# Eight-core transformer pair: last group's powers and values by token halves, roots per tile before the second attention, router ahead of a unit 0 in rounded parts

**Trace summary.** One profiled execution on the slowest core, in us unless ns is written; L12 is line 12 of the kernel. 1 busy time (PEld: TensorE's weight loads), 2 busy tenths in 40 slices (PEclk: granted clock), 3 DMA queues, 4 the chain that ended last, 5 costly groups with the idle time before them and its releaser, 6 DMA issues.

```text
span 89.7 us, 1662 instructions; the slowest of 8 cores (89.3 to 89.7 us)
## 1 busy us (share of the span) xinstructions
PE 78.0 (87%) x598; PEld 61.5 (69%) x598; DVE 60.9 (68%) x180; ACT 52.9 (59%) x87; POOL 42.4 (47%) x53
## 2 busy tenths in 40 slices
PE   4999999998898979973899858799999999999900
PEld 3558896577656647753664327399999999999900
DVE  2375584977766999995992764568676556376670
ACT  5157476776474999999999931664333323333610
POOL 6500304050099989999819940009499990000000
PEclk9999999999999655799999999999999999999996
DMA  1689999999600000000000000000000000000002
GB/s 28 148 245 279 269 357 334 342 328 380 247 16 4 0 0 7 0 0 0 0 0 0 0 7 0 0 0 4 0 0 7 0 0 4 0 0 0 0 0 58
DMA packets 2246, 6.88 MB, mean 77 GB/s; under 512 B 381, under 2 KB 1021, under 8 KB 2110
## 3 DMA queue, kind: packets, MB, share of 16 engines
q1 hardware_dynamic: 2094, 6.71, 23.7%
q10 hardware_dynamic: 144, 0.07, 0.3%
HBM read 6.65 MB, written 0.13 MB: 76 GB/s over the span
## 4 chain that ended last, share of the span: by engine, by line
PE 55%; ACT 26%; DVE 13%; issue 3%; DVEq 0%
PE bank L1072 11%; PE bank L801 8%; ACT sb_w L467 8%; ACT sb_w L484 7%; PE bank L1034 6%; PE bank L1036 6%; PE bank L1035 6%; ACT sb_w L489 5%; PE bank L804 3%; DVE sb_stats L525 2%; DVE sb_z L605 1%; ACT L492 1%; PE bank L974 1%; PE bank L941 1%; PE bank L1049 1%
## 5 line engine op out<-in xcount | busy, mean ns | idle before, releaser
L801 PE MATMUL bank<-sb_idle_high 128*128 128x256 bf16 x140 | 20.9, 300 | 3.9 <-ACT sb_w L484 2.3
L801 PEld LDWEIGHTS bank<-sb_idle_high 128*128 128x128 bf16 x140 | 14.5, 108 | 8.4 <-ACT sb_w L484 2.9
L514 ACT ACTIVATE sb_silu<-bank 128x256 f32<-128x256 f32 x22 | 8.5, 385 | 16.4 <-PE bank L1036 16.3
L371 POOL TENSOR_TENSOR sb_gu_low<-sb_gu_raw,sb_gu_high 128x512 fp32r<-128x512 f32 x11 | 14.1, 1280 | 0.8
L1034 PE MATMUL bank<-sb_x_high,sb_gu_high 128*128 128x256 f32 x42 | 13.5, 321 | 0.0
L1072 PE MATMUL bank<-sb_down_raw,sb_h 128*128 128x128 f32 (+1 forms) x88 | 13.2, 274 | 0.0
L775 DVE TENSOR_TENSOR sb_h<-bank,sb_silu 128x256 f32<-128x256 f32 (+2 forms) x23 | 9.3, 407 | 4.8 <-ACT sb_silu L514 4.7
L1036 PE MATMUL bank<-sb_x_high,sb_gu_low 128*128 128x256 f32 x42 | 11.8, 282 | 0.0
L1035 PE MATMUL bank<-sb_x_low,sb_gu_high 128*128 128x256 f32 x42 | 11.8, 281 | 0.0
L1072 PEld LDWEIGHTS bank<-sb_down_raw,sb_h 128*128 128x128 f32 (+1 forms) x88 | 11.7, 191 | 0.0
L1034 PEld LDWEIGHTS bank<-sb_x_high,sb_gu_high 128*128 128x128 f32 x42 | 8.0, 190 | 0.0
(11 more groups left out here) (209 smaller groups left out, 148.5 us busy)
## 6 DMA issues: line engine op xcount, KB each, us to landing
sb_gu_raw<-w_gu SPq DMA_DIRECT2D x3, 768.0 KB, 11.9
sb_down_raw<-w_down SPq DMA_DIRECT2D x1, 1536.0 KB, 18.5
sb_w_exp<-w_exp SPq DMA_DIRECT2D x1, 512.0 KB, 6.6
sb_gu_raw<-w_gu SPq DMA_DIRECT2D x1, 512.0 KB, 15.3
sb_front<-front SPq DMA_DIRECT2D x1, 384.0 KB, 8.1
sb_rows<-rows SPq DMA_DIRECT2D x1, 264.0 KB, 4.7
sb_sel_norms_raw<-sel_norms SPq DMA_DIRECT2D x1, 260.0 KB
sb_sel_lanes_raw<-sel_lanes SPq DMA_DIRECT2D x1, 256.0 KB, 7.5
```

The lines of the kernel that those rows point to most:

```text
L371: pool.tensor_tensor(gu_low[:, lanes], gu_raw[:, lanes], gu_high[:, lanes].bitcast(F32), ALU.subtract).then_inc(s["w_low"], 1)
L514: nc.scalar.activation(silu[u % RING][:], gu_banks[u % 4][:, 0:SEQ], ACT.Silu).then_inc(s["silu"], 1)
L801: mm(bank[at][:, 0:SEQ], idle_high[:, 0:P], idle_high[:], start=True, stop=True)
```

**Old kernel.**

- measured runs, us: 92.5 median of 3 (91.49, 92.50, 100.52)
- profiled execution, us: 91.53, span 89.7
- spans of the eight cores, us: 89.3 to 89.7, granted clock 0.948 to 0.962
- TensorE busy: 78.0 us, 87% of the span
- VectorE, ScalarE, GpSimd busy: 60.9, 52.9, 42.4 us
- shares of the chain that ended last: PE 55%, ACT 26%, DVE 13%, issue 3%
- TensorE's own pieces on that chain from 23.10 to 28.52 us: 4.0 us (0.58 + 0.22 + 0.84 + 0.65 + 0.45 + 1.23)

**Reference program.**

```python
# layer 0: gated linear attention, then a top-2 mixture of 8 square experts
x = layernorm(x + L0_attn(x)); x = layernorm(x + L0_ffn(x))
# layer 1, attention: 16 heads of 8 lanes, Shepard weights
Xn = (X - mean(X)) / sqrt(var(X) + 1e-5)
Q, K, V, G = split(Xn @ W_in.T + b_in)            # per head
dist = sqrt(max(|q|^2 + |k|^2 - 2 q.k, 0))
W = (1e-4 + dist) ** -2;  W = W / (1e-4 + sum(W))
x = layernorm(X + (G * (W @ V)) @ W_out.T + b_out)
# layer 1, feed-forward: top-2 of 8 experts, hidden 352
cw = top-2 softmax weights of x @ Wg.T
h = silu(x @ W1[e].T) * (x @ W3[e].T)             # all experts
x = layernorm(x + sum_e cw[e] * (h[e] @ W2[e].T))
```

**Patch.** It has four parts. (1) In the first layer, the second token tile of `xnT` is taken out of PSUM by ScalarE instead of VectorE. (2) Ahead of the second attention, root, reciprocal and centred values are made per tile; the number of filler products behind the statistics is 2 instead of 5, and the plain reciprocal stands behind the centred values. (3) The last run of powers is made in two instructions, one per token half; the last group's values are applied by token halves into two banks of PSUM, each half signalled and moved out by itself. (4) The router's logits stand ahead of unit 0, and unit 0 is made of rounded parts too, in the order high x high, low x high, high x low over both sides.

```diff
+            act.wait_ge(s["xnT_p"], 2)
+            nc.scalar.activation(xnT[:, P:SEQ], turned[1][:, 0:P], ACT.Identity, scale=col(LN_G), bias=col(LN_B)
+                                 ).then_inc(s["xnT_act"], 1)
...
-            act.wait_ge(s["stats2"], 2 * TILES)
-            nc.scalar.activation(std3[:], ln[2][1][:, :, 1], ACT.Sqrt, scale=1.0 + LN_EPS, bias=col(EPS_SQUARED)
-                                 ).then_inc(s["std3"], 1)
+            for t in range(TILES):
+                act.wait_ge(s["stats2"], 2 * t + 2)
+                nc.scalar.activation(std3[:, t:t + 1], ln[2][1][:, t, 1:2], ACT.Sqrt, scale=1.0 + LN_EPS, bias=col(EPS_SQUARED)
+                                     ).then_inc(s["std3"], 1)
...
             def powers(i):
                 act.wait_ge(s["logd"], i + 1)
-                part = runs[i]
-                nc.scalar.activation(part, part, ACT.Exp, scale=-2.0).then_inc(s["w"], 1)
+                for part in (runs[i],) if i < len(runs) - 1 else (runs[i][:, :, 0:P], runs[i][:, :, P:SEQ]):
+                    nc.scalar.activation(part, part, ACT.Exp, scale=-2.0).then_inc(s["w"], 1)
...
-            dve.wait_ge(s["std3"], 1)
-            nc.vector.reciprocal(rstd3[:], std3[:]).then_inc(s["rstd3"], 1)
+            for t in range(TILES):
+                dve.wait_ge(s["std3"], t + 1)
+                nc.vector.reciprocal(rstd3[:, t:t + 1], std3[:, t:t + 1]).then_inc(s["rstd3"], 1)
+                dve.wait_ge(s["rstd3"], t + 1)
+                normalise(xc, r2[:, t, :], 2, t, rstd3).then_inc(s["xc"], 1)
             dve.wait_ge(s["std2"], 1)
             nc.vector.reciprocal(ln[2][3][:], ln[2][2][:]).then_inc(s["rstd2"], 1)
-            dve.wait_ge(s["rstd3"], 1)
-            for t in range(TILES):
-                normalise(xc, r2[:, t, :], 2, t, rstd3).then_inc(s["xc"], 1)
...
+                else:
+                    for t in range(TILES):
+                        dve.wait_ge(s["avT_p"], n + 1 + t)
+                        nc.vector.tensor_scalar(avT[:, ORDER[n], t * P:(t + 1) * P], last_banks[t][:, 0:P], col(DEN), None, ALU.add
+                                                ).then_inc(s["avT"], 1)
...
             pe.wait_ge(s["stats2"], 2 * TILES)
-            keep_busy(BUSY[11], 4)
+            keep_busy(BUSY[13], 4)
...
+            def apply_last(kt, t):
+
+                for i in range(PER_GROUP):
+                    head = (GROUPS - 1) * PER_GROUP + i
+                    at = kt * SEQ + t * P
+                    last = mm(last_banks[t][i * SLOT:(i + 1) * SLOT, 0:P], values[:, kt, head, :], w[:, head, at:at + P],
+                              start=kt == 0, stop=kt == TILES - 1, tile_position=(0, i * SLOT))
+                return last
...
             pe.wait_ge(s["w"], 3)
-            apply(3, (0,))
+            pe.wait_ge(s["avT"], 2)
+            for t in range(TILES):
+                apply_last(0, t)
             turn_back(2)
-            pe.wait_ge(s["w"], 4)
-            apply(3, (1,))
+            for t in range(TILES):
+                pe.wait_ge(s["w"], 4 + t)
+                apply_last(1, t).then_inc(s["avT_p"], 1)
             turn_back(3)
...
+            for t in range(TILES):
+                last = mm(logits_bank[:, t * E:(t + 1) * E], x3T[:, t * P:(t + 1) * P], w_router[:, 1, :], start=True, stop=True)
+            last.then_inc(s["logits1_p"], 1)
+
+            def first_unit():
+
+                sides = tuple((gu_banks[0][:, i * SEQ:(i + 1) * SEQ], lanes) for i, lanes in enumerate((gate_of(0), up_of(0))))
+                pe.wait_ge(s["x_high"], 1)
+                for i, (out, lanes) in enumerate(sides):
+                    mm(out, gu_high[:, lanes], x_high[:], start=not i, stop=False)
+                for out, lanes in sides:
+                    mm(out, gu_low[:, lanes], x_high[:], start=False, stop=False)
+                pe.wait_ge(s["x_low"], 1)
+                for i, (out, lanes) in enumerate(sides):
+                    last = mm(out, gu_high[:, lanes], x_low[:], start=False, stop=i == 1)
+                return last
```

More of the change, by code:

```diff
@@ L105, in build @@
             in_gu0 in_gu1 in_gu2 in_gu3 in_down idle_high set stats0 std0 rstd0 xn
-            half_bias xnT_p xnT k_p gate_p q_p th gate_two kg kr q_exp qr k_exp feats ones w_vp_p w_vp b_v vp_p vp attn_p attn_dve attn_act
+            half_bias xnT_p xnT xnT_act k_p gate_p q_p th gate_two kg kr q_exp qr k_exp feats ones w_vp_p w_vp b_v vp_p vp attn_p attn_dve attn_act
             ctx_p den xb r1 stats1 std1 rstd1 x1 x1T_p x1T x1T_dve logits0_p logits0 y_p chain0 shifted0 exp0 picked0 coef0
@@ L201, in build @@
         first_slots, slot_banks = (bank[4], bank[5]), {1: bank[6], 2: bank[7], 3: bank[3]}
-        avT_banks, av_banks = bank[2:6], (bank[1], bank[7])
+        avT_banks, av_banks, last_banks = bank[2:5], (bank[1], bank[7]), (bank[5], bank[2])
         oT_banks, out_banks, x3T_banks = bank[3:5], (bank[6], bank[0]), bank[1:3]
@@ L547, in _ @@
                 normalise(xn, x[:, t, :], 0, t).then_inc(s["xn"], 1)
-            for t in range(TILES):
-                dve.wait_ge(s["xnT_p"], t + 1)
-                nc.vector.tensor_scalar(xnT[:, t * P:(t + 1) * P], turned[t][:, 0:P], col(LN_G), col(LN_B), ALU.mult, ALU.add
-                                        ).then_inc(s["xnT"], 1)
+            dve.wait_ge(s["xnT_p"], 1)
+            nc.vector.tensor_scalar(xnT[:, 0:P], turned[0][:, 0:P], col(LN_G), col(LN_B), ALU.mult, ALU.add).then_inc(s["xnT"], 1)
             nc.vector.tensor_scalar(half_bias[:], col(B_GATE), 0.5, None, ALU.mult).then_inc(s["half_bias"], 1)
@@ L670, in gather @@
                 dve.wait_ge(s["avT_p"], n + 1)
-                for part in ((slice(0, SEQ),) if n < GROUPS - 1 else (slice(0, P), slice(P, SEQ))):
-                    nc.vector.tensor_scalar(avT[:, ORDER[n], part], avT_banks[ORDER[n]][:, part], col(DEN), None, ALU.add
+                if n < GROUPS - 1:
+                    nc.vector.tensor_scalar(avT[:, ORDER[n], :], avT_banks[ORDER[n]][:, 0:SEQ], col(DEN), None, ALU.add
                                             ).then_inc(s["avT"], 1)
+                else:
[3 more added lines that the diff above has]
+                                                ).then_inc(s["avT"], 1)
             def values_and_gates():
@@ L820, in _ @@
             pe.wait_ge(s["in_gqk"], 16)
-            for t in range(TILES):
-                pe.wait_ge(s["xnT"], t + 1)
+            for t, done in enumerate(("xnT", "xnT_act")):
+                pe.wait_ge(s[done], 1)
                 last = mm(gate_bank[:, t * P:(t + 1) * P], w_gqk[:, 0:D], xnT[:, t * P:(t + 1) * P], start=True, stop=True)
@@ L967, in _, with apply @@
             last.then_inc(s["vg_p"], 1)
-            def apply(g, keys):
-                for kt in keys:
+            def apply(g):
+                for kt in range(TILES):
                     for i in range(PER_GROUP):
@@ L975, in apply @@
                                   start=kt == 0, stop=kt == TILES - 1, tile_position=(0, i * SLOT))
-                if kt == TILES - 1:
-                    last.then_inc(s["avT_p"], 1)
+                last.then_inc(s["avT_p"], 1)
+            def apply_last(kt, t):
[5 more added lines that the diff above has]
+                return last
             def turn_back(n):
@@ L995, in _ @@
             pe.wait_ge(s["w"], 1)
-            apply(1, (0, 1))
+            apply(1)
             pe.wait_ge(s["xb1"], 1)
@@ L1001, in _ @@
             pe.wait_ge(s["w_dve"], 1)
-            apply(0, (0, 1))
+            apply(0)
             turn_back(0)
             pe.wait_ge(s["w"], 2)
-            apply(2, (0, 1))
+            apply(2)
             turn_back(1)
             pe.wait_ge(s["w"], 3)
-            apply(3, (0,))
+            pe.wait_ge(s["avT"], 2)
+            for t in range(TILES):
+                apply_last(0, t)
             turn_back(2)
-            pe.wait_ge(s["w"], 4)
-            apply(3, (1,))
+            for t in range(TILES):
+                pe.wait_ge(s["w"], 4 + t)
+                apply_last(1, t).then_inc(s["avT_p"], 1)
             turn_back(3)
@@ L1036, in rounded_parts @@
                 return mm(out, gu_low[:, lanes], x_high[:], start=False, stop=True)
+            for t in range(TILES):
[12 more added lines that the diff above has]
+                return last
             for u in range(UNITS + DOWN):
                 if u < UNITS:
-                    if u == 1:
-                        pe.wait_ge(s["x_low"], 1)
                     if u >= 4:
@@ L1045, in _ @@
                         pe.wait_ge(s["w_low"], u // 2 + 1)
[L1046 to L1051, removed]
-                    last.then_inc(s["gu_p"], 1)
[L1053 to L1057, removed]
+                    if u == 0:
+                        last = first_unit()
+                    else:
+                        for i, lanes in enumerate((gate_of(u), up_of(u))):
```

(2 more changed lines are left out.)

**Forecast.** Short dependent steps bind the kernel where the change acts, TensorE's back-to-back matmuls from about 58 us to the end; 0.2 + 0.3 + 0.4 = 0.9 us off 91.5 to 92.5 gives 90.9 us, range 89.9 to 92.1.

**After the run.** Run time went down by 0.75%.

The changed kernel takes 91.03 us (median of 16 runs; the kernel before 91.56 in its 16). Seven of its 16 runs were slow ones of 93.3 to 93.9 us, in which some cores had a lower granted clock (0.90 to 0.91 instead of 0.95 to 0.96); the ratios here compare fast runs with fast runs, and the nine fast ones have a median of 90.97 us. The ratio is 0.9925, 95% interval 0.990 to 0.995: faster by about 0.7 us. The profiled execution has spans of 88.4 to 89.1 us over the cores, where the kernel before had 89.3 to 89.7.

The account below looks back on a forecast made before the run.

Parts of the forecast that it names:

- Roots per tile: Ahead of the second attention: tile 0's root done before tile 1's statistics, VectorE's two centred tiles ending near 23.1; 0.2 us.
- Token halves: Last head group: half the products and one half move remain last, the other half already out; net 0.3 us.
- Unit 0 of the second feed-forward in rounded parts: Second feed-forward's start: plain f32 products of 1.13 us become six rounded ones at 0.12 us, 0.72 us; 0.4 us saved.
- The router ahead: Ahead of unit 0: the router's 0.34 us now covers the making of the high part; within unit 0's 0.4 us.
- The first layer's tile on ScalarE: First layer: a second engine for the first tile transpose saves nothing, since TensorE is back to back there.
- The clock as the way to the slower side: Behind the statistics: three fewer fillers could bring the clock's fall forward, doubling TensorE's 4.0 us, to about 95.6 us.

**Why the prediction was right in direction and range, and wrong in the size of each term.**

The forecast was 90.9 us, 0.9 us less than before; measured were 91.03 us, a ratio of 0.9925 (0.990 to 0.995), about 0.7 us less. The main cause is that three short stretches of the critical path got shorter, each by itself: in the traces of the kernels with one part alone, 0.36 us from the roots per tile, 0.14 us from the token halves and 0.15 us from the router with unit 0. Their sum is 0.65 us; the whole change has the same three stage lengths (2.34, 2.53 and 3.23 us instead of 2.70, 2.68 and 3.37), and every other stage behind the moments of the second layer norm is the same to 0.02 us. Ahead of them the whole change gives back 0.07 us in the first layer, on all eight cores, so the traces account for 0.58 us, which the interval holds (0.46 to 0.92 us). As ratios to the kernel before, the three parts alone gave 0.9976, 0.9981 and 0.9986, whose product is 0.9943, inside the interval of the whole.

That the time came out so near is in part luck. The three terms were 0.16 us too small, 0.16 us too large and 0.25 us too large, so the first two errors cancel; and 90.9 us stands for 0.9 us taken off some 91.8, where the kernel before measured 91.56.

**Roots per tile: forecast 0.2 us, was 0.36.** The step was that VectorE, with the root of the first tile ready early, ends its second centred tile 0.2 us sooner, and nothing more. That much was right: the second centred tile is ready 23.18 - 22.14 = 1.04 us after the moments, where it was 23.30 - 22.07 = 1.23. What was left out is TensorE behind it. Before, TensorE's weight loads for the projections waited 0.17 us for ScalarE's copy of the transposed tile 0, and the projections held 0.84 us of the chain. After, tile 0 is transposed while VectorE still works on tile 1, and copied while TensorE turns tile 1 (the copy starts 1.00 us after the moments instead of 1.39); the projections follow the fillers without that wait and hold 0.68 us. With this part alone, the stage from moments to first square fell from 2.70 to 2.34 us.

**Token halves: forecast 0.3 us, was 0.14.** The step had the last products of the last head group halved, which is so (0.40 us of the chain instead of 0.62; 0.07 us more now passes before VectorE's move, for its second wait). It also had one half moved while the other is still multiplied, and that failed: TensorE makes both halves right after each other, and VectorE's two moves stay in one piece of 0.61 us. Dividing the last powers, counted in at a cost of 0.1 us, gains nothing (ScalarE needs 0.09 us more for them): with the token halves alone and the powers in one instruction, the stage took 2.55 us against 2.54 with them in two. TensorE comes to these products 0.95 us after the group's first one in either form, since it has the products of the first key tile and a turning back to do first. Moving that turning back one step later let VectorE start 0.43 us sooner and brought 0.03 us, as the second half's products then stood behind it.

**Unit 0 of the second feed-forward in rounded parts: forecast 0.4 us, was 0.15.** This is the term that was most mis-sized. The 1.13 us of the plain f32 products in the chain was set against six rounded products at 0.12 us. But 1.13 us was the price of the first products after a wait, 0.12 us that of products in a stream. The router's four products show the difference: 0.34 us behind other products, 0.61 us when they come first after the wait, 0.27 us more. Whoever is first pays it; taken off, the plain products cost about 0.86 us, and 0.86 - 0.72 = 0.14 us is about what was measured (0.15). The 0.10 us by which unit 0 now exceeds 0.72 was paid before by the first rounded product of unit 1. The same f32 shape, in a stream in the first layer (L825), takes 0.43 us for one product of 256 columns, which is 0.86 for two. The Trainium skill, "TensorE: Matmul & The Clock Gate", section "Step-by-step: what each phase is for", says that in a stream the drain of one matmul overlaps the fill of the next, while an isolated one cannot hide its drain; the trace agrees, with rounded products of 0.28 us each that follow each other every 0.12 us.

**The router ahead: right.** The step was that the router's products, put first, cover the rounding of the input into its high part on VectorE, and it held. With unit 0 in rounded parts and the router left behind it, the kernel became slower than the one before (ratio 1.0037, 1.0022 to 1.0052), as 0.31 us of rounding on VectorE then lay on the path. So the gain of this pair hangs on the order: rounded parts without it lose 0.24 us in the stage, with it they win 0.15.

**The first layer's tile on ScalarE: forecast nothing, and it gave no gain that can be seen.** TensorE is back to back there, and its q products start at 7.01 us on the slowest core in both traces (6.53 to 7.01 us over the cores before, 6.33 to 7.01 after). But the changed kernel then takes 0.07 us more from these products to the moments of the second layer norm, and none of the kernels without this part does. No run had it alone, so whether it costs the 0.07 us stays open.

**The clock as the way to the slower side: did not happen.** The fear was that fewer filler products on TensorE would bring the fall of its clock forward, at 4.0 us. Two fillers in place of five left the granted clock at 1.00 from 22 to 29 us, with the fall to about 0.6 in the stretch from 29 to 35 us in both kernels, where ScalarE's roots and not TensorE are on the path. The stage from the first square to the last group takes 25.48 us against 25.49.

**What to carry to other kernels.**

A row that stands right behind a wait holds the start as well as the work (0.27 us here); before an instruction is replaced, take its price from the same shape in the middle of a stream, and leave the start with whoever will be first. When two tiles are staggered, follow the first one through all engines: the gain can be larger than on the engine where the stagger is made (0.36 us where that engine showed 0.2). When an operand in a new form needs one more step on another engine, look for independent work to put ahead of it: here that order alone was 0.39 us, more than the cheaper products were worth. And for a change made of several sub-microsecond parts, cut the chain at events that all kernels share; these stages repeated within 0.02 us, where the whole time, with nine to twelve runs of a kernel, had intervals of 0.2 to 0.4 us.

**What the runs showed of the hardware that was not expected.**

The time from the program's start to the moments of the second layer norm differed by 0.4 us (22.00 to 22.40 us) among seven kernels that do the same up to there, more than any one part of the change was worth; the stages behind it that they share differed by no more than 0.02 us. Over all eight cores of these seven executions it was 21.43 to 22.40 us. All of this lies ahead of the first layer's q products, which start between 6.37 and 7.33 us; from there to the moments it is 15.04 to 15.10 us on every core. The statistics of the first tile, which wait for the input's transfer, start between 2.86 and 3.91 us, but the order of the cores is not the same there as at the q products (2.88 us and then 7.15 on one, 3.35 and then 6.73 on another), so the transfer's arrival alone doesn't explain it, and the rest stays open.
